# Graph attention and experts on one core: the exponential of a query tile as one operation over 2048 keys instead of two over 1024

## The chip, the cores and the metric

The kernel runs on one core of one Trainium2 chip. The metric is device time in microseconds (us) from one launch; lower is better. Engines are named as the profile names them: PE (TensorE matmul), PEld (its weight loads), DVE (VectorE), ACT (ScalarE), POOL (GpSimd), SP (the queue that issues most DMAs).

## What is computed

A graph attention layer with 8 heads over 2048 nodes, then a mixture of experts; all in float32. The change touches the attention alone, which is, cut to what matters:

```
adj     = maximum(adjacency, eye(2048))
keys    = einsum('nj,hjk->hnk', layernorm(x), Wks)      # same for queries, values
atts    = einsum('hqk,hmk->hqm', queries, keys) / 8 - 1e16 * (1 - adj)
atts    = softmax(atts, axis=-1)                        # over 2048 keys
x       = x + einsum('hqm,hmk,hko->qo', atts, values, Wo)
...                                                     # experts follow
```

## The kernel before, in words

Attention is cut into 32 chunks, `m = 4 * head + quarter`. A chunk is 512 queries of one head: four query tiles (`TC = 4`) of 128 queries, each against all 2048 keys. The work is a software pipeline over steps `n` = 0 to 33. In step `n` the scores of chunk `n` are made, the probabilities of chunk `n-1` are transposed and multiplied by the values, and the output of chunk `n-2` is finished. `plan(n)` writes out by hand the order of one step; every engine walks through that same list and does its own part of each item:

- `S(t, half)`: PE makes the scores of query tile `t` against 1024 keys into one of two PSUM slots; DVE adds the mask, writes them to `pr`, takes their maximum (L624) and so frees the slot. After the second half DVE turns the maximum into `nbias` (L629).
- `X`: ACT takes the exponential in place in `pr`, with `nbias` as bias and a row sum (L531). Before, there are two per query tile, one for each 1024 keys.
- `P(k)`, for `k` = 0 to 7: PE transposes two key tiles `kt = 2k, 2k+1` of chunk `n-1`, four 128x128 transposes each, into PSUM `pt` (L481, a ring of 3). ACT copies each to `ph` (L536), DVE subtracts to get the rest `pl` (L635), and PE multiplies both with the values into `po` (L415, L416), three key tiles behind. The transposes of `kt` wait for `pl` of `kt-3`; those of `kt` = 0 wait for all exponentials of their chunk.
- `E`: PE does the last three products of the previous chunk, ACT copies `po` to `oh` (L539), DVE makes the rest `ol` (L644).
- `W`: PE projects with Wo, ACT scales by `rinv` (one over the row sum) into `y` (L549), POOL adds `y` to `xacc` (L368).
- `K`: PE makes keys and queries of the next head; ACT copies `kh` and `q` (L520, L521), DVE their rests. It stands in `P(6)` and `P(7)` of every fourth step (`n % 4 == 3`).

There are three sorts of step. In a regular step, two score items stand ahead of `E`, so the last of eight stands behind `P(5)`; its last tile's exponential comes behind `P(6)`. A late step (`n` = 1 and every `n % 4 == 0` up to 28) has no scores ahead, and its last exponential comes at its very end. A step with `K` is regular, with `K` behind `P(6)` and `P(7)`. Steps 2 to 5 are the body of a loop that runs 7 times; steps 0, 1 and 30 to 33 are written out. ACT's order comes from `scalar_plan(n)`, which puts an exponential behind each `P` item. In step 0 ACT also copies the value projections (`V`, L525) to `v_stage`, which lies in `pr`; four DMAs store it as `v_all`, and DVE's first score operation of step 1 waits for the last of them, since it overwrites that place.

Of the kernel before, what the change touches and what calls it, by code (L numbers as in the profile page):

```python
# [9 lines left out]
ALU = mybir.AluOpType  # L10
# [8 lines left out]
P = 128  # L19
# [9 lines left out]
def attention_block(nc, sem, xacc, stats, mv, ident, x, adj, Wks, Wqs, Wvs, Wo, rows):  # L29
# [14 lines left out]
    with ExitStack() as ctx:  # L44
        def sb(name, shape, dt=F32):
            return ctx.enter_context(nc.sbuf_tensor(name, shape, dt))
# [26 lines left out]
        epsc = sb("epsc", [P, 1])  # L73
        mx = sb("mx", [P, 2 * TC, 2])
        nbias = sb("nbias", [P, 2 * TC])
        rsum = sb("rsum", [P, 2, 2, TC])
        rinv = sb("rinv", [P, 2, TC])

        slots = [psum(f"slot{i}", [P, SLOT_W]) for i in range(2)]
# [40 lines left out]
        s_oh = sem("s_oh")  # L120
        s_ol = sem("s_ol")
        s_rinv = sem("s_rinv")
        s_rsum = sem("s_rsum")
        s_tick = sem("s_tick")
        s_diag = sem("s_diag")
        s_pool_tick = sem("s_pool_tick")
# [11 lines left out]
        def is_late(n):  # L138


            return n == 1 or 0 < n < LAST and n % NC == 0
# [31 lines left out]
        def scalar_plan(n):  # L173

            out_, scored = [], []
            for it in plan(n):
                if it[0] == "S":
                    if n == 0 and it[2] == 1:  # L180
                        scored += [("X", it[1], 0), ("X", it[1], 1)]
                    continue
                if it[0] == "V":
                    out_.append(it)
                    out_, scored = out_ + scored[:1], scored[1:]
                    continue
                out_, scored = out_ + scored, []
                out_.append(it + (0,) if it[0] == "W" else it)
                if it[0] == "P" and n < LAST and it[1] >= 2 * is_late(n):
                    at = it[1] - 2 * is_late(n)  # L190
                    out_.append(("X", at // 2, at % 2))
                if it[0] == "P" and ("W", 0) in out_ and ("W", 1) not in out_:
                    out_.append(("W", 1))
            out_ += scored + ([("X", TC - 1, 0), ("X", TC - 1, 1)] if is_late(n) else [])
            return out_ + [("W", 1)] * (("W", 0) in out_ and ("W", 1) not in out_)


# [9 lines left out]
        def per(d):  # L207

            return sum(FIRST <= k[0] < FIRST + BODY for k in d)


        PER = dict(copies=64, half_tile=2 * BODY * TC, slot=per(SLOT), buf=per(SLOT) // 2, hi=per(HI),
                   two_hi=2 * per(HI), kt=BODY * NT, tile=BODY * TC, chunk=BODY, y=2 * BODY, v=4, head=1,
                   head2=2, qk=32, wo=32)

# [164 lines left out]
        def _(pe):  # L380
# [41 lines left out]
            def step(n, off):  # L422
                for it in plan(n):
# [16 lines left out]
                    elif kind == "V":  # L440
                        t = it[1]
                        if t == 0:
                            pe.wait_ge(s_wv, 2)
                        if t >= WAYS:
                            pe.wait_ge(s_vcopied, t - WAYS + 1)
                        nodes = slice(t * P, (t + 1) * P)
                        for j in range(J):
                            cols = slice(j * H * DK, (j + 1) * H * DK)
                            last = triple(pts[t % WAYS][:, :], xhT[:, j, nodes], xlT[:, j, nodes],
                                          wvh[:, cols], wvl[:, cols], j == 0, j == J - 1)  # L450
                        last.then_inc(s_vall, 1)
                    elif kind == "S":
                        _, t, half = it
                        o = slot(n, it, 0, off)
                        if t == 0 and half == 0 and n % NC == 0:

                            for a in range(2):
                                k = SLOT[max(n - 1, 0), ("K", a), 0]
                                pe.wait_ge(s_free[k % 2], k // 2 + 1 + off["buf"])
                            pe.wait_ge(s_copied, 64 * (n // NC + 1) + off["copies"])  # L460
                        first = n % NC * CQ + t * P
                        qt = q[:, first:first + P]
                        for b in range(2):
                            cols = slice((2 * half + b) * CQ, (2 * half + b + 1) * CQ)
                            pe.matmul(o[:, b * CQ:(b + 1) * CQ], qt, kh[:, cols], start=True, stop=False)  # L465
                            last = pe.matmul(o[:, b * CQ:(b + 1) * CQ], qt, kl[:, cols], start=False, stop=True)  # L466
                        last.then_inc(s_slot, 1)
                    elif kind == "P":
                        m = n - 1
                        for kt in (2 * it[1], 2 * it[1] + 1):  # L470
                            g = m * NT + kt
                            if kt == 0:
                                if m == 0:
                                    pe.wait_ge(s_vcopied, NT)
                                pe.wait_ge(s_prob, 2 * TC * n + off["half_tile"])
                                if m >= 1:
                                    pe.wait_ge(s_pl, g + off["kt"])
                            elif kt >= WAYS:
                                pe.wait_ge(s_pl, g - WAYS + 1 + off["kt"])
                            for t in range(TC):  # L480
                                last = pe.transpose(pts[kt % WAYS][:, t * P:(t + 1) * P],  # L481
                                                    pr[:, m % 2 * TC + t, kt * P:(kt + 1) * P], ident[:, :])
                            last.then_inc(s_pt, 1)
                            if kt >= LAG:
                                times_v(m, kt - LAG, off)
                    elif kind == "E":
                        for kt in range(NT - LAG, NT):
                            times_v(n - 2, kt, off)
                    elif kind == "W":
                        m = n - 2  # L490
                        o = slot(n, it, 0, off)
                        pe.wait_ge(s_ol, m + 1 + off["chunk"])
                        if m % NC == 0:
                            pe.wait_ge(s_wo, 2 * (m // NC + 1) + off["head2"])
                        for t in range(TC):
                            cols = slice(t * P, (t + 1) * P)
                            last = triple(o[:, t * D:(t + 1) * D], oh[:, cols], ol[:, cols], woh[:, :], wol[:, :], True, True)
                        last.then_inc(s_slot, 1)
                        if m % NC == NC - 1:
                            pe.wait_ge(s_slot, SLOT[n, it, 0] + 1 + off["slot"])  # L500
                            pe.sem_inc(s_wo_used)

            attention(pe, step, ("slot", "buf", "kt", "half_tile", "chunk", "v", "head2", "copies"))

        @block.scalar
        def _(act):
# [7 lines left out]
            def step(n, off):  # L514
                for it in scalar_plan(n):
# [9 lines left out]
                        act.activation(v_stage[:, :, t, :], pts[t % WAYS][:, :].rearrange("p (h k) -> p h k", k=DK),  # L525
                                       ACT.Copy).then_inc(s_vcopied, 1)
                    elif kind == "X":
                        _, t, half = it
                        i, cols = n % 2 * TC + t, slice(half * SLOT_W, (half + 1) * SLOT_W)
                        act.wait_ge(s_max, n * TC + t + 1 + off["tile"])  # L530
                        act.activation(pr[:, i, cols], pr[:, i, cols], ACT.Exp, bias=nbias[:, i:i + 1], scale=EXP_SCALE,  # L531
                                       accum_out=rsum[:, n % 2, half, t:t + 1]).then_inc(s_prob, 1)
                    elif kind == "P":
                        for kt in (2 * it[1], 2 * it[1] + 1):
                            act.wait_ge(s_pt, (n - 1) * NT + kt + 1 + off["kt"])
# [22 lines left out]
        def _(dve):  # L558
# [39 lines left out]
            def step(n, off):  # L598
                for it in plan(n):
# [31 lines left out]
                    elif kind == "P":  # L631
                        m = n - 1
                        for kt in (2 * it[1], 2 * it[1] + 1):
                            dve.wait_ge(s_ph, m * NT + kt + 1 + off["kt"])
                            dve.tensor_tensor(pl[:, kt % RING, :], pts[kt % WAYS][:, :], f32(ph[:, kt % RING, :]), ALU.subtract).then_inc(s_pl, 1)  # L635
                            if kt == 0:

                                dve.tensor_tensor(rinv[:, m % 2, :], rsum[:, m % 2, 0, :], rsum[:, m % 2, 1, :], ALU.add).then_inc(s_rsum, 1)
                            if kt == 1:
                                dve.wait_ge(s_rsum, m + 1 + off["chunk"])  # L640
                                dve.reciprocal(rinv[:, m % 2, :], rinv[:, m % 2, :]).then_inc(s_rinv, 1)
                    elif kind == "E":
                        dve.wait_ge(s_oh, n - 1 + off["chunk"])
                        dve.tensor_tensor(ol[:, :], po[:, :], f32(oh[:, :]), ALU.subtract).then_inc(s_ol, 1)  # L644

            attention(dve, step, ("slot", "buf", "kt", "chunk", "hi", "two_hi"))


            dve.wait_ge(s_add, 2 * (LAST - 1))
# [626 lines left out]
```

## Time and profile before

| | |
|---|---|
| Time of 3 runs | 1188.78 to 1190.01 us, median 1189.46 |
| Profiled execution | span 1190.1 us; the highest of the runs is 1190.01 |
| Busy share of the span | PE 87%, PEld 71%, DVE 79%, ACT 65%, POOL 21% |
| Stretch of steps 2 to 33 | about 107 to 904 us |

The busy share is an average over the attention and the experts; a busy PE is not PE at its peak, since the ends of matmuls are modelled. What counts in a pipeline like this is, at each place, which wait ends last.

### The profile page before, as it was taken

How to read it: one execution, taken by the hardware profiler on the slowest of the kernel's cores; microseconds unless marked ns; L12 is line 12 of the kernel's file. 1: busy time of each engine (PE TensorE's matmuls, PEld its weight loads, DVE VectorE, ACT ScalarE, POOL GpSimd, SP SyncE). 2: the span in 40 equal slices, each digit the busy share in tenths (PEclk: the TensorE clock that was granted, in tenths of full speed). 3: DMA queues.
4: the chain of work that ended last, by engine and by line, in shares of the span. 5: the costliest groups of instructions: out<-in, count | busy, mean ns of one | idle time of the engine just before them, and what ended most of it. 6: DMA issues, size and time to landing. Idle time of an engine off the chain costs nothing. (4 is left out here: it accounts for less than half of the span.)

```text
span 1190.1 us, 20177 instructions
## 1 busy us (share of the span) xinstructions
PE 1034.9 (87%) x5668; PEld 841.1 (71%) x5669; DVE 938.5 (79%) x1916; ACT 770.8 (65%) x1450; POOL 247.5 (21%) x291
## 2 busy tenths in 40 slices
PE   3779999999999999999999999999996885999910
PEld 2668877778787877778777877877885653777710
DVE  7579978888797888888798888878886484888833
ACT  1458878787787878778787877878874332444400
POOL 3120112002111200211020021102002364112155
PEclk9899999999999999999999999999998687999965
DMA  9990010010001001000100010010002982233234
GB/s 152 150 333 12 1 42 22 1 36 22 6 0 36 27 1 33 22 8 0 36 27 1 20 29 14 0 36 9 1 1 58 259 291 90 88 101 101 84 112 122
DMA packets 51022, 70.84 MB, mean 60 GB/s; under 512 B 11856, under 2 KB 41232, under 8 KB 50704
## 3 DMA queue, kind: packets, MB, share of 16 engines
q1 hardware_dynamic: 43472, 51.33, 15.2%
q0 software_dynamic: 7488, 18.88, 7.3%
q14 instruction: 47, 0.39, 0.1%
q8 instruction: 15, 0.25, 0.1%
HBM read 51.32 MB, written 23.07 MB: 63 GB/s over the span
## 5 line engine op out<-in xcount | busy, mean ns | idle before, releaser
L635 DVE TENSOR_TENSOR pl<-pt,ph 128x512 fp32r<-128x512 f32 x512 | 333.3, 684 | 61.0 <-ACT ph L536 59.6
L624 DVE CUSTOM_DVE_ANT_0 pr<-slot,mask 128x1024 f32<-128x1024 f32 x256 | 309.4, 1217 | 42.3 <-issue 27.2
L536 ACT ACTIVATE ph<-pt 128x512 fp32r<-128x512 f32 x512 | 292.9, 598 | 70.6 <-PE pt L481 55.8
L481 PE MATMUL pt<-ident,pr 128*128 128x128 f32 x2048 | 300.3, 274 | 27.4 <-DVE pl L635 19.7
L531 ACT ACTIVATE pr<-pr,nbias 128x1024 f32<-128x1024 f32 x256 | 294.1, 1149 | 37.5 <-DVE nbias L629 37.3
L481 PEld LDWEIGHTS pt<-ident,pr 128*128 128x128 f32 x2048 | 249.3, 141 | 89.7 <-DVE pl L635 23.8
L415 PE MATMUL po<-ph,v 128*128 128x512 f32 x512 | 236.7, 462 | 2.3 <-PE slot L397 2.0
L465 PE MATMUL slot<-kh,q 128*128 128x512 f32 x512 | 204.9, 400 | 20.0 <-DVE mx L624 13.5
L368 POOL TENSOR_TENSOR xacc<-xacc,y 128x512 f32<-128x512 f32 x64 | 82.8, 1294 | 620.8 <-ACT y L549 620.8
L466 PE MATMUL slot<-kl,q 128*128 128x512 f32 x512 | 201.7, 394 | 0.0
L416 PE MATMUL po<-pl,v 128*128 128x512 f32 x512 | 201.4, 393 | 0.0
L465 PEld LDWEIGHTS slot<-kh,q 128*128 128x128 f32 x512 | 96.4, 188 | 46.7 <-DVE mx L624 19.2
L466 PEld LDWEIGHTS slot<-kl,q 128*128 128x128 f32 x512 | 96.5, 188 | 20.7
L415 PEld LDWEIGHTS po<-ph,v 128*128 128x128 f32 x512 | 97.0, 190 | 9.9 <-DVE pl L635 6.4
L416 PEld LDWEIGHTS po<-pl,v 128*128 128x128 f32 x512 | 97.9, 191 | 3.5
L980 PE MATMUL ps_h<-w,xT 128*128 (+1 forms) x256 | 97.9, 507 | 0.0
L1027 ACT ACTIVATE sg<-gg,acts 128x192 f32<-128x192 f32 x64 | 29.1, 455 | 88.9 <-DVE gg L1204 88.9
L549 ACT ACTIVATE y<-slot,rinv 128x256 f32<-128x256 f32 x128 | 53.4, 469 | 26.7 <-PE slot L397 24.9
L998 PE MATMUL ps_y<-w,teT 96*128 (+1 forms) x256 | 67.7, 388 | 0.0
L980 PEld LDWEIGHTS ps_h<-w,xT 128*128 128x128 f32 x256 | 45.7, 199 | 18.4 <-issue 2.5
L1194 DVE TENSOR_TENSOR hb<-ps_h,b 128x384 f32<-128x384 f32 x64 | 35.6, 556 | 23.1 <-PE ps_h L980 22.8
L531 ACT ACTIVATION_READ_ACCUMULATOR pr<-pr,nbias 128x1 f32 x256 | 49.8, 194 | 0.0
(156 smaller groups left out, 1178.2 us busy)
## 6 DMA issues: line engine op xcount, KB each, us to landing
expert_rows<-y SPq DMA_DIRECT2D x1, 6144.0 KB, 36.9
w<-in_L_ffn_expert_w_dram SPq DMA_DIRECT2D x16, 384.0 KB, 10.3
xin<-expert_rows SPq DMA_DIRECT2D x48, 128.0 KB, 2.1
expert_results<-yo POOLq DMA_DIRECT2D x48, 128.0 KB, 2.0
mask<-in_adj_dram POOLq DMA_DIRECT2D x4, 1024.0 KB, 28.3
kh<-kh SPq DMA_DIRECT2D x16, 256.0 KB, 3.4
kl<-kl SPq DMA_DIRECT2D x16, 256.0 KB, 3.1
v_all<-pr SPq DMA_DIRECT2D x4, 1024.0 KB, 10.4
```

The lines of the kernel that those rows point to most:

```text
L368: pool.tensor_tensor(xt, xt, y[:, :, :], ALU.add).then_inc(s_add, 1)
L415: pe.matmul(po[:, :], v[:, kt, :], ph[:, kt % RING, :], start=(kt == 0), stop=False)
L416: last = pe.matmul(po[:, :], v[:, kt, :], pl[:, kt % RING, :], start=False, stop=(kt == NT - 1))
L465: pe.matmul(o[:, b * CQ:(b + 1) * CQ], qt, kh[:, cols], start=True, stop=False)
L466: last = pe.matmul(o[:, b * CQ:(b + 1) * CQ], qt, kl[:, cols], start=False, stop=True)
L481: last = pe.transpose(pts[kt % WAYS][:, t * P:(t + 1) * P], pr[:, m % 2 * TC + t, kt * P:(kt + 1) * P], ident[:, :])
L531: act.activation(pr[:, i, cols], pr[:, i, cols], ACT.Exp, bias=nbias[:, i:i + 1], scale=EXP_SCALE, accum_out=rsum[:, n % 2, half, t:t + 1] ...
L536: act.activation(ph[:, kt % RING, :], pts[kt % WAYS][:, :], ACT.Copy).then_inc(s_ph, 1)
L624: dve.tensor_tensor_reduce(pr[:, i, cols], slots[k % 2][:, :], mask[:, qt, cols], 1.0, -3.0e38, ALU.add, ALU.max, mx[:, i, half:half + 1]) ...
L635: dve.tensor_tensor(pl[:, kt % RING, :], pts[kt % WAYS][:, :], f32(ph[:, kt % RING, :]), ALU.subtract).then_inc(s_pl, 1)
L980: last = pe.matmul(ps_h[b][:, 0:HID], xT[:, b, j, :], w1[:, e, j, :], start=(j == 0), stop=(j == J - 1))
L998: last = pe.matmul(ps_y[b][:, 0:D], teT[:, b, j, :], w2[:, e, j, :], start=(j == 0), stop=(j == JI - 1))
```

## The change

The two exponentials of a query tile become one over 2048 keys. The row sum then has one value in place of two, so DVE's addition of the two sums goes, and the reciprocal stands where the addition stood. `scalar_plan` puts the one exponential where the first half stood. Semaphore `s_prob` counts one per tile in place of two.

```diff
-        rsum = sb("rsum", [P, 2, 2, TC])
+        rsum = sb("rsum", [P, 2, TC])
...
                     if n == 0 and it[2] == 1:
-                        scored += [("X", it[1], 0), ("X", it[1], 1)]
+                        scored += [("X", it[1])]
...
                     at = it[1] - 2 * is_late(n)
-                    out_.append(("X", at // 2, at % 2))
+                    out_ += [("X", at // 2)] if at % 2 == 0 else []
...
-            out_ += scored + ([("X", TC - 1, 0), ("X", TC - 1, 1)] if is_late(n) else [])
+            out_ += scored + ([("X", TC - 1)] if is_late(n) else [])
...
-                                pe.wait_ge(s_prob, 2 * TC * n + off["half_tile"])
+                                pe.wait_ge(s_prob, TC * n + off["tile"])
...
-                        act.activation(pr[:, i, cols], pr[:, i, cols], ACT.Exp, bias=nbias[:, i:i + 1], scale=EXP_SCALE,
-                                       accum_out=rsum[:, n % 2, half, t:t + 1]).then_inc(s_prob, 1)
+                        act.activation(pr[:, i, :], pr[:, i, :], ACT.Exp, bias=nbias[:, i:i + 1], scale=EXP_SCALE,
+                                       accum_out=rsum[:, n % 2, t:t + 1]).then_inc(s_prob, 1)
...
                             if kt == 0:
-
-                                dve.tensor_tensor(rinv[:, m % 2, :], rsum[:, m % 2, 0, :], rsum[:, m % 2, 1, :], ALU.add).then_inc(s_rsum, 1)
-                            if kt == 1:
-                                dve.wait_ge(s_rsum, m + 1 + off["chunk"])
-                                dve.reciprocal(rinv[:, m % 2, :], rinv[:, m % 2, :]).then_inc(s_rinv, 1)
+                                dve.wait_ge(s_prob, TC * n + off["tile"])
+                                dve.reciprocal(rinv[:, m % 2, :], rsum[:, m % 2, :]).then_inc(s_rinv, 1)
```

The order on ACT at the end of a regular step (here step 2, from `P(6)` on), before; L536 is the copy of a transposed key tile, L531 the exponential of the last query tile, L539 the first operation of the next step:

```order
100 L536 ACTIVATE ph<-pt0 128x512
101 L535 REGISTER_ALU
102 L536 ACTIVATE ph<-pt1 128x512
103 L530 REGISTER_ALU
104 L531 ACTIVATE pr,rsum<-pr,nbias 128x1024
105 L535 REGISTER_ALU
106 L536 ACTIVATE ph<-pt2 128x512
107 L535 REGISTER_ALU
108 L536 ACTIVATE ph<-pt0 128x512
109 L531 ACTIVATE pr,rsum<-pr,nbias 128x1024
110 L538 REGISTER_ALU
111 L539 ACTIVATE oh<-po 128x512
```

The same place with the change (its lines are one lower):

```order
93 L534 REGISTER_ALU
94 L535 ACTIVATE ph<-pt1 128x512
95 L529 REGISTER_ALU
96 L530 ACTIVATE pr,rsum<-pr,nbias 128x2048
97 L534 REGISTER_ALU
98 L535 ACTIVATE ph<-pt2 128x512
99 L534 REGISTER_ALU
100 L535 ACTIVATE ph<-pt0 128x512
101 L537 REGISTER_ALU
102 L538 ACTIVATE oh<-po 128x512
```

The second half has moved from behind the last two copies (`kt` = 14 and 15) to ahead of them.

The end of step 0 on ACT, before; L525 is the copy of a value projection, and the last of them is that of node tile 15:

```order
32 L525 ACTIVATE pr<-pt2 128x8x64
33 L531 ACTIVATE pr,rsum<-pr,nbias 128x1024
34 L525 ACTIVATE pr<-pt0 128x8x64
35 L531 ACTIVATE pr,rsum<-pr,nbias 128x1024 x2
36 L536 ACTIVATE ph<-pt0 128x512
```

And with the change:

```order
30 L524 ACTIVATE pr<-pt2 128x8x64
31 L530 ACTIVATE pr,rsum<-pr,nbias 128x2048
32 L524 ACTIVATE pr<-pt0 128x8x64
33 L535 ACTIVATE ph<-pt0 128x512
```

Here the last copy now stands behind the exponential of query tile 3; before, it stood behind the second half of tile 2.

## Rows read from the trace of the kernel before

**Rows 1.** Windows: busy us (and instructions) of PE, PEld, DVE, ACT, POOL; PE clock; DMA.

```profile
106.80:903.90 797.10, 761.70 (x4468) 638.01 (x4468) 674.09 (x1215) 638.76 (x1161) 121.08 (x116) 1.00 0.07 16
```

**Rows 2.** Waits of PE and PEld in that stretch: us in total, times, longest.

```profile
PE pt L481 <- DVE pl L635: 19.7, 15, 1.8
PE slot L465 <- DVE mx L624: 10.6, 13, 1.2
...
PEld pt L481 <- ACT pr L531: 4.1, 8, 0.6
```

**Rows 3.** Groups of ACT there: count | busy us, mean ns | idle before.

```profile
L536 ACT ACTIVATE ph<-pt 128x512 fp32r<-128x512 f32 x496 | 283.5, 598 | 65.4 <-PE pt L481 50.8 <-ACT y L549 5.1
L531 ACT ACTIVATE pr<-pr,nbias 128x1024 f32<-128x1024 f32 x240 | 275.8, 1149 | 30.0 <-DVE nbias L629 29.8
...
L520 ACT ACTIVATE kh<-slot 64x1024 fp32r<-64x1024 f32 x14 | 14.3, 1022 | 13.2 <-PE slot L397 13.2
```

**Rows 4.** Timeline of ACT, end of step 6, start of 7: start us, us, what.

```profile
441.24 1.14 ACT L531 ACTIVATE pr<-pr,nbias 128x1024 f32<-128x1024 f32 x1
...
442.37 1.07 ACT L536 ACTIVATE ph<-pt 128x512 fp32r<-128x512 f32 x2
```

**Rows 5.** Timeline of DVE over the same boundary of steps.

```profile
440.82 0.21 DVE L629 TENSOR_SCALAR nbias<-mx 128x1 f32<-128x1 f32 x1
440.95 1.28 DVE L635 TENSOR_TENSOR pl<-pt,ph 128x512 fp32r<-128x512 f32 x2
442.99 1.29 DVE L635 TENSOR_TENSOR pl<-pt,ph 128x512 fp32r<-128x512 f32 x2 [0.76 <-ACT ph L536]
444.19 1.22 DVE L624 CUSTOM_DVE_ANT_0 pr<-slot,mask 128x1024 f32<-128x1024 f32 x1
...
445.33 1.22 DVE L624 CUSTOM_DVE_ANT_0 pr<-slot,mask 128x1024 f32<-128x1024 f32 x1
...
446.60 0.21 DVE L629 TENSOR_SCALAR nbias<-mx 128x1 f32<-128x1 f32 x1
446.84 0.69 DVE L644 TENSOR_TENSOR ol<-po,oh 128x512 fp32r<-128x512 f32 x1
447.45 0.68 DVE L635 TENSOR_TENSOR pl<-pt,ph 128x512 fp32r<-128x512 f32 x1
```

**Rows 6.** Timeline of PE: transposes of `kt` = 2 and 3 in step 7.

```profile
447.81 1.04 PE L481 MATMUL pt<-ident,pr 128*128 128x128 f32 x8
```

**Rows 7.** Timeline of PE at the loop's edge, start of step 6.

```profile
423.32 0.60 PE L481 MATMUL pt<-ident,pr 128*128 128x128 f32 x4
424.96 0.66 PE L481 MATMUL pt<-ident,pr 128*128 128x128 f32 x4 [1.04 <-DVE pl L635]
```

**Rows 8.** Timeline of DVE at that edge.

```profile
421.00 1.23 DVE L624 CUSTOM_DVE_ANT_0 pr<-slot,mask 128x1024 f32<-128x1024 f32 x1 [2.61 <-issue]
...
424.22 0.68 DVE L635 TENSOR_TENSOR pl<-pt,ph 128x512 fp32r<-128x512 f32 x1
```

**Rows 9.** Timeline of ACT and of PE, end of late step 8.

```profile
500.30 1.14 ACT L531 ACTIVATE pr<-pr,nbias 128x1024 f32<-128x1024 f32 x1
...
501.12 0.39 PE L416 MATMUL po<-pl,v 128*128 128x512 f32 x1
501.58 1.09 PE L481 MATMUL pt<-ident,pr 128*128 128x128 f32 x8
```

**Rows 10.** Timeline of ACT, `K` in step 7.

```profile
467.13 1.02 ACT L520 ACTIVATE kh<-slot 64x1024 fp32r<-64x1024 f32 x1 [1.48 <-PE slot L397]
```

**Rows 11.** Timeline of ACT at the end of step 0.

```profile
74.49 0.58 ACT L525 ACTIVATE pr<-pt 128x512 f32<-128x512 f32 x1
76.58 1.15 ACT L531 ACTIVATE pr<-pr,nbias 128x1024 f32<-128x1024 f32 x1 [1.51 <-DVE nbias L629]
```

**Rows 12.** Timeline of DVE, first score operation of step 1; windows (GB/s last).

```profile
86.37 1.23 DVE L624 CUSTOM_DVE_ANT_0 pr<-slot,mask 128x1024 f32<-128x1024 f32 x1 [2.48 <-DMA v_all<-pr]
...
84.00:85.00 1.00, 1.00 (x8) 0.83 (x7) 0.00 (x0) 0.00 (x0) 0.00 (x0) 1.00 1.02 339
```

More of the change, by code:

```diff
@@ L122, in attention_block @@
         s_rinv = sem("s_rinv")
-        s_rsum = sem("s_rsum")
         s_tick = sem("s_tick")
@@ L209, in per @@
             return sum(FIRST <= k[0] < FIRST + BODY for k in d)
-        PER = dict(copies=64, half_tile=2 * BODY * TC, slot=per(SLOT), buf=per(SLOT) // 2, hi=per(HI),
+        PER = dict(copies=64, slot=per(SLOT), buf=per(SLOT) // 2, hi=per(HI),
                    two_hi=2 * per(HI), kt=BODY * NT, tile=BODY * TC, chunk=BODY, y=2 * BODY, v=4, head=1,
@@ L501, in step @@
                             pe.sem_inc(s_wo_used)
-            attention(pe, step, ("slot", "buf", "kt", "half_tile", "chunk", "v", "head2", "copies"))
+            attention(pe, step, ("slot", "buf", "kt", "tile", "chunk", "v", "head2", "copies"))
         @block.scalar
@@ L527, in step @@
                     elif kind == "X":
-                        _, t, half = it
-                        i, cols = n % 2 * TC + t, slice(half * SLOT_W, (half + 1) * SLOT_W)
+                        _, t = it
+                        i = n % 2 * TC + t
                         act.wait_ge(s_max, n * TC + t + 1 + off["tile"])
-                        act.activation(pr[:, i, cols], pr[:, i, cols], ACT.Exp, bias=nbias[:, i:i + 1], scale=EXP_SCALE,
-                                       accum_out=rsum[:, n % 2, half, t:t + 1]).then_inc(s_prob, 1)
+                        act.activation(pr[:, i, :], pr[:, i, :], ACT.Exp, bias=nbias[:, i:i + 1], scale=EXP_SCALE,
+                                       accum_out=rsum[:, n % 2, t:t + 1]).then_inc(s_prob, 1)
                     elif kind == "P":
@@ L644, in step @@
                         dve.tensor_tensor(ol[:, :], po[:, :], f32(oh[:, :]), ALU.subtract).then_inc(s_ol, 1)
-            attention(dve, step, ("slot", "buf", "kt", "chunk", "hi", "two_hi"))
+            attention(dve, step, ("slot", "buf", "kt", "tile", "chunk", "hi", "two_hi"))
             dve.wait_ge(s_add, 2 * (LAST - 1))
```

## The prediction

> **What bounds the kernel now.** I read the busy shares first, then the windows, the waits of PE, and last the timeline of one boundary between two steps. The change touches ACT, and the shares only say that all three compute engines are well used. The window over steps 2 to 33 says more [rows 1]: in 797.1 us PE is busy for 761.7, DVE for 674.1 and ACT for 638.8, at a granted clock of 1.00, the 2.4 GHz level. PE is the bound; ACT has 158 us to spare. So what ACT saves is worth nothing by itself: it counts only where PE waits for ACT, directly or through DVE. The waits of PE [rows 2] are 19.7 us in 15 pieces for a rest `pl` and 10.6 us in 13 pieces for DVE to free a score slot. For an exponential only the weight loads wait, 4.1 us in 8 pieces. The question is therefore what one long operation on ACT does to the `pl` that PE waits for.
>
> **The price of the one operation.** The trace has no exponential over 2048. One over 1024 takes 1149 ns, and the copies over 512 and 1024 elements take 598 and 1022 ns [rows 3]: 424 ns for 512 more, so 848 ns for 1024 more, and 1149 + 848 = 2.00 us for the whole. What stands behind a half exponential starts 442.37 - 441.24 = 1.13 us after it [rows 4]; behind the whole one it starts 1.13 + 0.85 = 1.98 us after. Two halves take 2.26. So ACT saves 0.28 us a tile, 36 us over 128 tiles, and whatever stood behind a first half and ahead of the second now comes 0.85 us later. Bounds for this 0.85: it can't be under the 0.85 of the elements unless the exponential's slope is below that of the copy, which no row suggests; it can't be over 1.13, where the fixed part would not be saved at all. I take 0.85.
> The Trainium skill (ScalarE: Activation LUTs, section "What ACT_TABLE_LOAD costs") gives 280 ns plus 0.833 ns an element for such an operation, by which the whole one would be an estimated 1.99 us. The skill (Perfetto Trace Analysis, section "Optimizing Scalar/DVE Operations") also has a rule that speaks against this change: where ACT isn't saturated but causes gaps on other engines, splitting its operations lets work finish sooner. By that rule, the trace would agree: ACT is at 80% of rows 1.
>
> **End of a regular step.** Here the 0.85 us matters. Behind `P(5)` there are no more scores on PE until the next step, and the copies of `kt` 14 and 15 now stand behind the whole exponential. Before, the half exponential starts at 441.24 and `pl` 14 on DVE at 442.99, after DVE was idle for 0.76 us for just this copy [rows 5]. So `pl` 14 moves by the full 0.85. From there DVE has no gap: `pl` 14, `pl` 15, two score operations (444.19, 445.33), the bias at 446.60, `ol` at 446.84, `pl` 0 at 447.45. The only slack is ahead of `ol`: an operation starts 0.13 us behind a bias (440.82 and 440.95), but `ol` started 0.24 behind; it waited 0.11 for `oh`. So `pl` 0 of the next step comes 0.85 - 0.11 = 0.74 later, at 448.19. PE's transposes of `kt` = 3 wait for it. From a place where they did wait, `pl` 0 at 424.22 [rows 8] and the transposes at 424.96 [rows 7], they start 0.74 us after it. That was 448.19 before and will be 448.93. PE by itself reaches them at 448.25: eight transposes take 1.04 us and four take 0.60 [rows 6, 7], so the second four start 0.44 after 447.81. The margin was 0.06, and PE now stands still for 448.93 - 448.25 = 0.68 us. Since PE is the bound, nothing gives this back; the engines then run on as before, all of them 0.7 us later.
>
> Which boundaries: steps with `n % 4 == 2` to the next, 8 of them, 8 x 0.68 = 5.4 us. From `n % 4 == 1` to `2` across the loop's edge, 6 of them: there DVE stands still for 2.61 us with the label issue before its first score operation [rows 8], which I read as the branch of the loop, behind `pl` 15; PE already waits 1.04 us at the transposes of `kt` = 3 [rows 7], so there is no margin, `ol` doesn't wait for `oh`, and all of the 0.85 comes through: 6 x 0.85 = 5.1. Step 29 to 30, the same without a branch: about 0.75. Step 31 to 32, where no scores follow and the product of `kt` = 14 waits for its `pl` directly: 0.85. Sum 12.1 us.
>
> **The middle of a step.** A whole exponential behind `P(0)`, `P(2)` and `P(4)` holds up the copies behind it by up to 0.85 us too. But each `P` there has a score item behind it (about 0.9 us of PE), and the transposes wait for the `pl` of three key tiles back. Walking step 7 through with these starts, DVE stays the later one only for `pl` 2 (0.4 us ahead of need) and elsewhere there is a microsecond; in compensation the place behind `P(3)` and `P(5)` has no exponential any more. I count nothing. If that cover were gone in one place of each step it would be some 0.3 us x 30 = 9 us; this goes into the risk.
>
> **Steps with `K`.** The last exponential now ends 0.85 us later than its first half did, but the next thing on ACT, `kh` at 467.13, had waited 1.48 us for PE [rows 10]. A cover of 1.48 is more than 0.85. Nothing is lost, and the second half between `P(7)` and the second `kh` goes; that `kh` waits for PE as well. Zero, 7 times.
>
> **End of a late step.** There both halves stand together at the end: the second starts at 500.30, the transposes of `kt` = 0 at 501.58, while PE's last product began at 501.12 and takes 0.23 until the next can start [rows 9], so PE was ready at 501.35. The whole exponential ends 0.28 earlier, which gives PE these 0.23 us. It is the wait of 8 pieces in rows 2. Gain 8 x 0.23 = 1.8 us.
>
> **The removed addition.** It stands behind `pl` 0 and ahead of `pl` 1, and the reciprocal takes that place; the sum goes from DVE behind `pl` 1. That is not on the path to `kt` = 3, which has `pl` 0. The reciprocal's new wait for the exponentials is over long before. Zero.
>
> **Step 0.** The last value copy stood at 74.49, ahead of the exponential of tile 3, which waited for its bias until 76.58 [rows 11]. Now it stands behind that: 76.58 + 1.98 = 78.56, so 4.07 us later. The last store of `v_all` waits for it, and DVE's first score operation of step 1 waits for the store (2.48 us, until 86.37) [rows 12]. But the store of 1 MB took from about 75.1 to 86.4, 11.3 us, where 1 MB at 339 GB/s is 3.1 us: some 8 us of this are a queue of earlier transfers, and the DMA engines are still full at 84 to 85 [rows 12]. A store issued 4.07 us later should still come to the end of that queue. I take +0.3; bounds 0 and 4.07.
>
> **Sum.** 12.1 - 1.8 + 0.3 = +10.6 us. The profiled execution's span is 1190.1, and the runs' median is 1189.46, 0.6 below; the difference goes onto the median: 1200.1 us, 0.9% slower.
>
> **Rivals.**
> 1. Hidden: the delay at the end of regular steps is taken up somewhere (DVE's score operations could start earlier than I think, or PE's wait is only a modelled one). For it: a margin exists at all. Against it: DVE has no gap from 442.99 to 447.45. It would leave -1.8 + 0.3, so 1188.0 us: no change by what a measurement of this kernel can tell (0.2%, 2.4 us).
> 2. Faster: the waits for the exponentials give back all of the 4.1 us of the weight loads, and the rest is hidden: 1185.4. It needs over 0.3 us from each of the eight late ends, where the row of PE gives 0.23, and no loss at the regular ones; it decides from 2.4 us. (If ACT were the bound, 36 us would come back; its 158 us of idle time speak against it.)
> 3. The branch absorbs: the 2.61 us at the loop's edge could be counted from something earlier than `pl` 15, such as the arrival of instructions, and then a later `pl` 15 is free there. 1200.1 - 5.1 = 1195.0.
> 4. More: the start isn't hidden (+3.8), or the whole exponential holds up the following by 1.13 instead of 0.85 (16 x 0.28 = 4.5), or the middle of a step pays: 1204 to 1209.
>
> **How the numbers follow.** Chances: the forecast with 1197 to 1203 0.48; the branch absorbs, 1193 to 1197 0.17; more 0.15; hidden 0.14; faster 0.06. Cases 1, 3 and 4 of slower add up to 0.80, no change to 0.14, faster to 0.06. For 8 in 10 the range leaves out the hidden and the faster case: 1193.0 to 1206.5.
>
> **What would show it.** Right: ACT's exponential near 2.0 us x128 and its busy time lower; DVE's idle time before `pl` at the end of a regular step grown from 0.76 to about 1.6; a new wait of PE for `pl` of about 0.7 us in the steps after `n % 4 == 2`, so that the 15 pieces of rows 2 become some 23 and their sum about 31 us; the wait of weight loads for the exponential gone from late ends; the first score operation of step 1 still near 86.4. Wrong: a start of step 1 near 90, a DVE gap at the loop's edge shorter than 2.6, waits within a step, or a granted clock under 1.00 in the attention, since PE now stands still more often (waits of 1.8 us have not lowered it so far).

## The result, and the profile after

The changed kernel takes 1203.14 us (median of 4 runs, 1200.22 to 1210.17) against 1189.74 for the kernel before (4 runs, 1188.78 to 1191.53): a ratio of 1.0122, 95% interval 1.0091 to 1.0153. A second set of runs gave 1202.68 against 1189.44, ratio 1.0110 (1.0092 to 1.0129). It is about 13 us, 1.1 to 1.2%, slower. Forecast was 1200.1 with a range of 1193.0 to 1206.5.

One plain correction to the section of rows: the steps that it calls 6, 7 and 8 are steps 14, 15 and 16. The loop body is steps 2 to 5, and the times belong to a turn two rounds later; each is the same item at the same place of its round, so the argument holds for every round.

The page of the changed kernel, engines and ACT's largest groups (line, engine, operation, shapes, count, then busy us and mean ns of one, then idle before):

```profile
span 1201.6 us, 19917 instructions
...
PE 1037.9 (86%) x5668; PEld 840.9 (70%) x5669; DVE 933.4 (78%) x1884; ACT 733.7 (61%) x1194; POOL 247.0 (21%) x291
...
L535 ACT ACTIVATE ph<-pt 128x512 fp32r<-128x512 f32 x512 | 288.9, 596 | 104.6 <-PE pt L480 99.3
...
L530 ACT ACTIVATE pr<-pr,nbias 128x2048 f32<-128x2048 f32 x128 | 256.5, 2004 | 52.5 <-DVE nbias L628 52.2
```

The change did what it says: ACT is busy 37 us less (770.8 before), and one exponential takes 2004 ns where 2.00 us were estimated. PE does the same work and the span is longer, so the time lies in waits. PE's waits over the same steps, which answer to [rows 2] (us in total, times, longest):

```profile
PE pt L480 <- DVE pl L634: 24.1, 24, 1.8
PE slot L464 <- DVE mx L623: 14.9, 13, 2.0
...
PE po L414 <- DVE pl L634: 1.2, 1, 1.2
```

```profile
PEld pt L480 <- ACT pr L530: 2.0, 8, 0.3
```

There are 24 waits for a rest `pl` where there were 15, 4.3 us more for a score slot, a new wait of 1.2 (at the end of step 31), and the weight loads' wait for the exponential is halved, where the prediction expected it gone. (A wait counts from the modelled end of the matmul ahead, so these sums are smaller than the time lost.)

The boundary of [rows 4 to 6] in the changed kernel, ACT:

```profile
444.70 0.60 ACT L535 ACTIVATE ph<-pt 128x512 fp32r<-128x512 f32 x1 [0.30 <-PE pt L480]
445.20 2.00 ACT L530 ACTIVATE pr<-pr,nbias 128x2048 f32<-128x2048 f32 x1
447.10 0.19 ACT L530 ACTIVATION_READ_ACCUMULATOR pr<-pr,nbias 128x1 f32 x1
447.19 1.07 ACT L535 ACTIVATE ph<-pt 128x512 fp32r<-128x512 f32 x2
450.17 0.60 ACT L538 ACTIVATE oh<-po 128x512 fp32r<-128x512 f32 x1 [1.91 <-PE po L415]
```

DVE there, and PE:

```profile
447.81 1.29 DVE L634 TENSOR_TENSOR pl<-pt,ph 128x512 fp32r<-128x512 f32 x2 [1.58 <-ACT ph L535]
449.01 1.21 DVE L623 CUSTOM_DVE_ANT_0 pr<-slot,mask 128x1024 f32<-128x1024 f32 x1
...
451.42 0.21 DVE L628 TENSOR_SCALAR nbias<-mx 128x1 f32<-128x1 f32 x1
451.55 0.68 DVE L640 TENSOR_TENSOR ol<-po,oh 128x512 fp32r<-128x512 f32 x1
452.15 0.68 DVE L634 TENSOR_TENSOR pl<-pt,ph 128x512 fp32r<-128x512 f32 x1
```

```profile
451.78 0.60 PE L480 MATMUL pt<-ident,pr 128*128 128x128 f32 x4
452.88 0.66 PE L480 MATMUL pt<-ident,pr 128*128 128x128 f32 x4 [0.50 <-DVE pl L634]
453.29 0.47 PE L414 MATMUL po<-ph,v 128*128 128x512 f32 x1
```

The last of these in the kernel before:

```profile
448.60 0.47 PE L415 MATMUL po<-ph,v 128*128 128x512 f32 x1
```

The exponential holds the copies of `kt` 14 and 15 for 1.99 us (445.20 to 447.19; 1.13 in [rows 4]). DVE waits 1.58 for them instead of 0.76, then has no gap through two score operations, bias and `ol` (now 0.13 behind the bias, so the slack ahead of it is used up), and `pl` 0 comes so late that the transposes of `kt` = 3 have a new wait. They start 0.73 us after `pl` 0, as taken from the loop's edge. Counted from the start of `oh` in the same step, they start at 2.71 us here and at 2.03 before, 0.68 later; the product behind them starts 0.41 behind their start here and 0.35 before (448.60 less 448.25), which adds 0.06.

At the loop's edge, DVE and PE [rows 7, 8]:

```profile
421.09 1.29 DVE L634 TENSOR_TENSOR pl<-pt,ph 128x512 fp32r<-128x512 f32 x2 [1.50 <-ACT ph L535]
424.97 1.23 DVE L623 CUSTOM_DVE_ANT_0 pr<-slot,mask 128x1024 f32<-128x1024 f32 x1 [2.59 <-issue]
```

```profile
426.26 0.50 PE L464 MATMUL slot<-kh,q 128*128 128x512 f32 x1 [1.96 <-DVE mx L623]
...
428.92 0.66 PE L480 MATMUL pt<-ident,pr 128*128 128x128 f32 x4 [1.03 <-DVE pl L634]
```

DVE's idle time of 2.6 us (the label issue) stands behind the later `pl` 15 and moves with it. PE loses the time at the first wait, for the slot (1.13 before), and not at `kt` = 3 (1.04 before).

**By steps.** The operation `oh` on ACT stands once in each step, so the distance from one `oh` to the next is a step's length. Summed by kind of step, in us more than in a second trace of the kernel before (the last run told of below), worked out from these starts:

| What | forecast | after | after, 2nd trace |
|---|---|---|---|
| up to the first `oh` (start, step 0) | +0.3 | +0.83 | -0.01 |
| `n % 4 == 2` to the next, 8 times | +5.4 | +6.0 | +6.0 |
| loop's edge, 6 times | +5.1 | +7.74 | +5.86 |
| of this, one edge with a stretch at half clock | 0 | 3.35 | 1.71 |
| step 29 to 30, and 31 to 32 | +1.6 | +1.8 | +1.8 |
| end of a late step, 8 times | -1.8 | -1.44 | -1.48 |
| late steps themselves, 7 times | 0 | +0.29 | +0.23 |
| sum to the last `oh` | 10.6 | 15.2 | 12.4 |

In the third row the five edges without such a stretch have 0.82 to 0.98 us each in the first trace and 0.79 to 0.88 in the second. In the second row step 31 is taken with 0.75, as in the others, and the rest of its length put to 31 to 32. Behind the last `oh`, where nothing was changed, the four traces take 284.4 to 287.0 us in no order of before and after, so whole times of single executions say less than these sums.

**The clock.** One edge of the first trace is longer by 3.4 us and not by 0.85. Windows around it (busy PE, PEld, DVE, ACT, POOL, then the granted clock, as a share of 2.4 GHz):

```profile
520.00:534.00 14.00, 12.14 (x71) 9.95 (x70) 9.40 (x17) 8.46 (x13) 1.81 (x3) 1.00 0.04 11
534.00:541.00 7.00, 6.30 (x24) 4.92 (x22) 5.64 (x11) 3.66 (x5) 0.00 (x0) 0.51 0.00 1
541.00:555.00 14.00, 14.00 (x89) 12.02 (x87) 11.50 (x21) 11.38 (x18) 2.58 (x2) 1.00 0.00 0
```

and PE at its beginning:

```profile
532.82 0.50 PE L464 MATMUL slot<-kh,q 128*128 128x512 f32 x1 [1.86 <-DVE mx L623]
...
535.49 1.12 PE L480 MATMUL pt<-ident,pr 128*128 128x128 f32 x4 [0.70 <-DVE pl L634]
```

PE waits 1.86 us for the slot and gets through four score products; in the transposes that follow, from 534 to 541, its clock is granted at the lower level of 1.2 GHz, and four transposes behind a wait take 1.12 us instead of 0.66. This costs 3.35 - 0.85 = 2.5 us. The granted clock in the attention was 1.00 before [rows 1], waits of 1.8 us included.

### The profile page after: what moved, and what is told of

The parts are those of the page before. It is cut to its first block and busy times, and to the rows that moved or that the text cites. A ratio compares the mean times of both kernels' runs of the same rounds, so it can differ in the third digit from the quotient of the medians.

```text
span 1201.6 us, 19917 instructions
## 1 busy us (share of the span) xinstructions
PE 1037.9 (86%) x5668; PEld 840.9 (70%) x5669; DVE 933.4 (78%) x1884; ACT 733.7 (61%) x1194; POOL 247.0 (21%) x291
## 3 DMA queue, kind: packets, MB, share of 16 engines
q1 hardware_dynamic: 43472, 51.33, 14.9%
## 5 line engine op out<-in xcount | busy, mean ns | idle before, releaser
L535 ACT ACTIVATE ph<-pt 128x512 fp32r<-128x512 f32 x512 | 288.9, 596 | 104.6 <-PE pt L480 99.3
L480 PE MATMUL pt<-ident,pr 128*128 128x128 f32 x2048 | 304.1, 275 | 31.1 <-DVE pl L634 24.1
L530 ACT ACTIVATE pr<-pr,nbias 128x2048 f32<-128x2048 f32 x128 | 256.5, 2004 | 52.5 <-DVE nbias L628 52.2
L905 POOL DMA_DIRECT2D expert_results<-yo x48 | 26.0, 542 | 114.0 <-DVE yo L1212 113.7
```

Source lines behind the costliest of these rows:

```text
L480: last = pe.transpose(pts[kt % WAYS][:, t * P:(t + 1) * P], pr[:, m % 2 * TC + t, kt * P:(kt + 1) * P], ident[:, :])
L530: act.activation(pr[:, i, :], pr[:, i, :], ACT.Exp, bias=nbias[:, i:i + 1], scale=EXP_SCALE, accum_out=rsum[:, n % 2, t:t + 1]).then_inc(s ...
L535: act.activation(ph[:, kt % RING, :], pts[kt % WAYS][:, :], ACT.Copy).then_inc(s_ph, 1)
```

## The experiments

Each ratio compares runs on one chip. The kernel before had 1189.84 us beside experiments 1 to 4, 1189.44 beside 5, 6, 8 and 9, and 1190.02 beside 7. What is given by steps is against the second trace of the kernel before (experiment 9), as in the table.

**1. The last tile in halves.** The kernel before, with tiles 0 to 2 whole:

```diff
+        WHOLE = {0, 1, 2}
...
-                    out_.append(("X", at // 2, at % 2))
+                    if at // 2 not in WHOLE:
+                        out_.append(("X", at // 2, at % 2))
+                    elif at % 2 == 0:
+                        out_.append(("X", at // 2, 2))
...
-                        i, cols = n % 2 * TC + t, slice(half * SLOT_W, (half + 1) * SLOT_W)
+                        i, cols = n % 2 * TC + t, slice(0, N) if half == 2 else slice(half * SLOT_W, (half + 1) * SLOT_W)
```

The lines left out fit the counts of the semaphores and put the sum of a whole exponential into the first of the two places for row sums, the other being set to zero once; DVE's addition of the two stays.

> Query tiles 0, 1 and 2 have one exponential over 2048 keys, placed as in the changed kernel; tile 3 keeps its two halves at the places of the kernel before (behind P(6) and behind P(7), or both at the end of a late step). So 96 of 128 tiles are whole, and only the one at the end of a step is not. Theory (the loss is the last exponential of a regular step, ahead of the copies of kt 14 and 15): 1189.7 + 0.4 for the start, about 1190, no change; the time to kt 3 of the next step as before; no half-clock stretch within the attention. Rival (a long operation on ACT anywhere holds up what is behind it, so the loss goes with the number of whole ones): three quarters of the loss of 13.4, about 1200.

Measured: 1192.88, ratio 1.0027 (1.0017 to 1.0036), +3.0 us. 96 of the 128 tiles are whole and most of the loss is gone, so the rival that counts whole ones (1200) falls. But 1190 was too low. By steps it has +0.14 us in each step with `n % 4 == 3` and +0.3 in each of the steps 30 and 31, some 0.75 in all at late steps and their ends, and 0.1 in all at the six edges. These come to 2.4 us; the rest of what the trace shows, 1.0 us, stands ahead of the first `oh`, and that start differs between executions of one kernel. The transposes of `kt` = 3 start 2.04 us behind `oh`, as before, and the granted clock stays at 1.00, both as expected. So the whole exponentials in the middle of a step are nearly covered, not fully; where in the step the 0.14 arises was not followed.

**2. Only the last tile whole.** The same edit with `WHOLE = {3}`:

> Only query tile 3 has one exponential over 2048 keys, placed as in the changed kernel (ahead of the copies of kt 14 and 15); tiles 0 to 2 keep their halves and places. Theory: the whole loss of the changed kernel, 1200 to 1203. Rival (loss by the number of whole exponentials): a quarter of it, 1193.

Measured: 1201.66, ratio 1.0104 (1.0087 to 1.0120), +11.8 us. A quarter of the whole exponentials makes nearly all of the loss. By steps: +0.75 us in each `n % 4 == 3`, +0.67 to +1.04 at the edges without a half-clock stretch, -0.28 at each late end; `kt` = 3 starts 2.70 us behind `oh`. DVE still adds the two row sums here, so the removed addition has no part in the loss. Its PE waits are close to the changed kernel's (24.1 in 24 and 14.9 in 13):

```profile
PE pt L486 <- DVE pl L641: 23.3, 23, 1.8
PE slot L470 <- DVE mx L630: 15.1, 14, 2.0
```

**3. The new order with the old halves.** Nothing whole, only the place:

```diff
-                    out_, scored = out_ + scored[:1], scored[1:]
+                    out_, scored = out_ + scored[:2], scored[2:]
...
-                    out_.append(("X", at // 2, at % 2))
+                    out_ += [("X", at // 2, 0), ("X", at // 2, 1)] if at % 2 == 0 else []
```

The first pair of lines does the same in step 0.

> The kernel before with its 256 half exponentials, but both halves of a tile stand together where the changed kernel has its one: only the order is changed, nothing is saved on ACT. Theory: the copies of kt 14 and 15 are held up by 1.13 us in place of 0.85, so the changed kernel's loss and 16 x 0.28 = 4.5 us more, and no gain at the late ends (1.4): 1203 + 5.9 = 1209, or more by stretches at half clock. Rival (the length of one operation is the cause, since others can't get between): about as before, 1190.

Measured: 1224.02, ratio 1.0287 (1.0271 to 1.0303), +34 us. The sign is the theory's and the size is not: 15 us more than 1209. The steps `n % 4 == 3` have +1.01 each, 0.26 more than the changed kernel, as expected from 0.28. The rest is elsewhere: late steps +0.46 each and the steps behind them +0.6 (expected nothing), the edges +1.4 to +3.6, and the start +1.4. In the late step 16 PE's wait for a slot is 0.99 us where it was 0.55. Inside a late step a delay of 1.13 us is thus not covered where 0.85 is, to about 0.03. That limit wasn't in my sum. Five of its six edges also have a stretch at half clock. So the one long operation is the cheaper way to have this order. Halves or whole, what stands ahead of the two copies sets the loss: with 1.13 us there (one half) none, with 1.99 (the whole) 0.75 us a step, with 2.26 (both halves) 1.01.

**4. Whole, but the last behind the copies.** The changed kernel, with the exponential of tile 3 behind `P(7)` in regular steps without `K`:

```diff
-                    out_ += [("X", at // 2)] if at % 2 == 0 else []
+                    late_last = not is_late(n) and not (n % NC == NC - 1 and n < LAST - 1)
+                    out_ += [("X", at // 2)] if (at % 2 == 0 and at < 6) or at == 6 + late_last else []
```

> The changed kernel, all exponentials whole, but in regular steps without K the last one stands behind P(7), that is behind the copies of kt 14 and 15, not ahead of them. Theory (the order at that place is the cause, not the length): the copies start as soon as PE has them, pl 14 comes some 0.7 us earlier than in the kernel before, PE's waits for kt 3 vanish at steps n%4==3, and at the loop's edge they shrink from about 2.2 to 1.5 if the 2.6 us of DVE there follow pl 15. Late ends keep their gain of 1.4: about 1189.7 - 1.4 - 4 = 1184, and 1188 if the 2.6 us don't follow. Rival (length is the cause): the 12 us stay, 1200 to 1203. Second rival: the transposes of kt 0 now wait for the last exponential; in the rows of before they start 446.00 and the exponential would end by 445.0, so this should cost nothing; if it does, PE shows waits for pr L530.

Measured: 1189.03, ratio 0.9993 (0.9984 to 1.0003). With all 128 whole the loss of 13 us is gone: the cause is that this one exponential stands ahead of the two copies, not that it is long. The time is not the 1184 of the theory: by steps -0.35 at each edge (not -0.7), -0.17 at each late end, +0.14 in `n % 4 == 3` and +0.7 in all in steps 30 to 32. At the edge to step 14, DVE in this trace:

```profile
415.31 0.69 DVE L635 TENSOR_TENSOR pl<-pt,ph 128x512 fp32r<-128x512 f32 x1 [0.22 <-ACT ph L536]
418.54 1.22 DVE L624 CUSTOM_DVE_ANT_0 pr<-slot,mask 128x1024 f32<-128x1024 f32 x1 [2.54 <-issue]
```

Counted from `oh`, `pl` 14 is 0.74 us earlier than before, but `pl` 15 ends only 0.42 earlier: its copy now waits for PE's transposes. The expectation had put the 0.7 on `pl` 15 too. The second rival is true in one place: the transposes of `kt` = 0 in step 32 wait for the exponential:

```profile
PE pt L481 <- ACT pr L531: 0.5, 1, 0.5
```

**5. The third one place later too.** Against the changed kernel:

```diff
-                    out_ += [("X", at // 2)] if at % 2 == 0 else []
+                    has_k = n % NC == NC - 1 and n < LAST - 1
+                    places = (0, 2, 4, 6) if is_late(n) else (0, 2, 5, 6) if has_k else (0, 2, 5, 7)
+                    out_ += [("X", places.index(at))] if at in places else []
```

> All exponentials whole; in regular steps the third stands behind P(5) in place of P(4) and the last behind P(7) in place of P(6) (behind P(6) where K follows). With the last one behind P(7) alone, the trace had -3.4 us against before at the last oh, of which +0.12 us in each of 8 steps (7, 11, ...) came from the third, which holds up the copies of kt 10 and 11. Theory: these 8 x 0.12 go, so 1 us less than that kernel: 1188.0 where that was 1189.0. Rival: the third behind P(5) holds up the copies of kt 12 and 13 instead and with them the rests at the end; then the same or more, 1189 to 1191.

Measured: 1187.78, ratio 0.9992 (0.9983 to 1.0001). By steps the `n % 4 == 3` keep +0.16, so the expected step failed: the third tile's exponential costs the same behind `P(5)`. The ratios of experiments 4 and 5 can't be told apart.

**6. Halves, only the last tile's moved.**

```diff
-                    out_.append(("X", at // 2, at % 2))
+                    later = not is_late(n) and not (n % NC == NC - 1 and n < LAST - 1)
+                    if at < 6 or not later:
+                        out_.append(("X", at // 2, at % 2))
+                    elif at == 7:
+                        out_ += [("X", 3, 0), ("X", 3, 1)]
```

> The kernel before with all its halves; only the two halves of tile 3 in regular steps without K both stand behind P(7), in place of behind P(6) and P(7). No exponential is whole. Theory (what counts is only what stands ahead of the copies of kt 14 and 15): as much as the same move gave with whole ones, without their gain of 1.4 at late ends and without their 0.12 in 8 steps: 0.57 us at each of 6 loop's edges and nothing at steps n%4==3, so -3.4 us by the trace, about 1186.4 to 1187. Rival (the gain came from the saved ACT time): no change, 1189.8.

Measured: 1187.27, ratio 0.9980 (0.9970 to 0.9990), -2.2 us. With no whole exponential at all, moving both halves behind the copies is a small gain, -0.32 us at each edge by steps where 0.57 was expected. ACT at the end of step 14:

```profile
439.24 0.60 ACT L540 ACTIVATE ph<-pt 128x512 fp32r<-128x512 f32 x1 [0.30 <-PE pt L485]
440.15 0.60 ACT L540 ACTIVATE ph<-pt 128x512 fp32r<-128x512 f32 x1 [0.30 <-PE pt L485]
440.64 1.15 ACT L535 ACTIVATE pr<-pr,nbias 128x1024 f32<-128x1024 f32 x1
```

The two copies wait for PE only, and the exponential comes behind them.

**7. The last tile whole, behind the copies.** Experiment 2 with the place of experiment 4:

```diff
-                    elif at % 2 == 0:
+                    elif at == (7 if not is_late(n) and not (n % NC == NC - 1 and n < LAST - 1) else 6):
                         out_.append(("X", at // 2, 2))
```

> Only query tile 3 has one exponential over 2048 keys, and in regular steps without K it stands behind P(7); tiles 0 to 2 keep their halves and places. It joins what gave something and leaves out what cost: the move behind the copies (1187.3 with halves), the gain of 0.2 us at 8 late ends, and no whole exponential of tile 2, which cost 0.13 us in 8 steps. Theory: 1187.3 - 1.5, about 1185.8, and by steps 0 at n%4==3 to 0, -0.2 at late ends, -0.5 at the edges. Rival (the gains don't add, since the loop's edge takes them up): 1187.3 or more.

Measured: 1185.29, ratio 0.9964 (0.9953 to 0.9976), -4.7 us, 0.4% faster than the kernel before, and 0.5 from what was expected: the gains add. By steps: 0.04 in `n % 4 == 3`, -0.29 at each late end, -0.29 at each edge. PE's waits:

```profile
PE pt L486 <- DVE pl L641: 19.5, 15, 1.8
PE slot L470 <- DVE mx L630: 7.7, 13, 0.8
```

The 15 pieces for `pl` are those of before, and the slot's wait is 2.9 us shorter than in [rows 2]. Part of these 2.9 is the slower edge of that first trace (experiment 9).

**8. The changed kernel again.**

> The changed kernel once more, with more rounds and a second trace. The first trace had 10.7 us by the eight, six and two ends of steps, and 2.7 us by one stretch of 6.8 us at half the clock just behind a loop's edge. Theory: the 10.7 us are in every execution, the stretches come and go, so the times spread from about 1200 up in steps of some 2 to 3 us and the median is about 1202; by steps, this trace shows the same 0.6 to 0.8 us again. Rival: the clock is the whole difference; then an execution without a stretch is as fast as before.

Measured: 1202.68 (1201.08 to 1204.16), the ratio given above. By steps the same, with one stretch at half clock behind the first edge, costing 1.71 - 0.83 = 0.9 us. Without it the sum to the last `oh` would be 11.5. The rival falls.

**9. The kernel before again.**

> The kernel before, traced a second time, to see what changes from one execution to the next. Between the two traces of before and after, the loop's edge cost 0.64 us more in place of 0.85, and there DVE's idle time was 2.34 to 2.59 us in the trace of after and 2.49 to 2.63 in that of before. If that idle time varies by execution, this trace shows another value than 2.6 at some edges, and its sum to the last oh differs from 903.9 by up to 6 x 0.2 = 1.2 us. If it belongs to the code, it shows 2.6 at all six.

Measured: 1189.32. DVE's idle time at the six edges is 2.38, 2.34, 2.45, 2.45, 2.33 and 2.33 us where it was 2.63, 2.62, 2.61, 2.49, 2.56 and 2.59, and the last `oh` stands 1.9 us earlier (1.2 of it at the edges, 0.5 at the start). So this idle time belongs to the execution too, not to the code alone. (The record doesn't say whether both traces are from one chip; but within single traces of other runs it also spans 0.2 us.) One edge of it:

```profile
415.96 1.29 DVE L635 TENSOR_TENSOR pl<-pt,ph 128x512 fp32r<-128x512 f32 x2 [0.67 <-ACT ph L536]
419.70 1.23 DVE L624 CUSTOM_DVE_ANT_0 pr<-slot,mask 128x1024 f32<-128x1024 f32 x1 [2.45 <-issue]
```

What stands in this idle time, in the same trace from 415.5 to 420.5 us, in 40 slices of 0.125 us (busy tenths of the DMA engines, then the queue: packets, MB, share):

```profile
DMA  0000000000000000200000000000000000002000
...
q14 instruction: 2, 0.02, 1.3%
```

The first packet of 8 KB, of the queue that the profile calls instruction, starts 0.29 us behind the end of `pl` 15 (417.25). At all 66 edges of the eleven traces such a packet starts 0.28 to 0.62 us behind `pl` 15, and the score operation 2.03 to 2.24 us behind the packet's start. In the first trace of before the packet starts 0.52 to 0.56 behind at five of six edges, in this one 0.28 to 0.30 at all: that is the difference of 0.2. That DVE waits for its next instructions there is inferred from this order; no run changed it.

## Why the prediction was right

- **Price of the long operation.** Right: 2004 ns against 2.00 us, and 1.99 us to what stands behind it against 1.98.
- **End of a regular step.** Right in mechanism, place and nearly in size: 0.75 us against 0.68. The chain is in the rows above link by link, and experiments 2 and 4 show it from both sides: with only that tile whole the loss is there, with only that tile moved it is gone. The delay of the transposes of `kt` = 3 is the forecast 0.68 itself (2.71 less 2.03 behind `oh`). The rest is the 0.06 by which the product behind them starts later once PE has stood still. It isn't the middle of the step, since experiment 2 has the same 0.75.
- **Loop's edge.** The size is right against a second trace of before (0.79 to 0.98 without a half-clock stretch, against 0.85). Against the first trace, on which the prediction rested, it is 0.54 to 0.86, because the idle time there was longer by 0.2. The place was off: the wait grew at the slot, not at `kt` = 3, where it stayed at 1.03; that is also why the waits for `pl` sum to 24.1 us and not to the 31 of the prediction. The rival that the branch absorbs the delay falls for a later `pl` 15, and nearly so for an earlier one: in experiments 4 to 7 `pl` 15 ends some 0.4 us earlier, counted from `oh`, the idle time behind it is 2.42 to 2.67 us, and the edges gain 0.15 to 0.45. The 0.1 us or so that doesn't follow is in the start of the instruction packet, 0.38 to 0.62 us behind `pl` 15 there.
- **Middle of a step.** Counted as nothing; experiment 1 shows 0.14 us in each step `n % 4 == 3` and 2.4 us in all behind the first `oh` for 96 whole tiles. It is small at 0.85 and large at 1.13, as experiment 3 shows for late steps, so the cover was thin. In the changed kernel this can't be seen apart from the ends of steps.
- **Late ends.** Mechanism right, the size 1.4 to 1.5 instead of 1.8 us. The weight loads' wait for the exponential went from 4.1 to 2.0 us and not to nothing. (The 0.23 in the prediction is the distance between the starts of two products, 500.89 and 501.12; [rows 9] shows the 0.39 that one takes.)
- **Step 0.** Right. The last value copy went from 74.49 to 77.64, and DVE's first score operation stands at 85.89, before it was 86.37 [rows 12]; the second traces have 85.03 after and 85.91 before. The later store is hidden.

```profile
77.64 0.58 ACT L524 ACTIVATE pr<-pt 128x512 f32<-128x512 f32 x1
```

```profile
85.89 1.23 DVE L623 CUSTOM_DVE_ANT_0 pr<-slot,mask 128x1024 f32<-128x1024 f32 x1 [2.59 <-DMA v_all<-pr]
```

- **What the sum lacked.** The clock. I wrote that the waits so far had not lowered it, and gave it no price. A granted clock under 1.00 stood among its signs of being wrong, and it came. It makes 2.5 and 0.9 us in the two traces. Without it they have 12.7 and 11.5 us to the last `oh` against a second trace of before, of which the start, different in every execution, is +0.8 and 0; the terms that the change sets come to 11.9 and 11.5 against 10.3. So the sum holds to 1.6 us. The first median, 1203.14, is 3.0 above the forecast; the range allowed for that, but by other causes (the start, 1.13 for 0.85, the middle of a step), and the clock was not one of them. That one of the eight runs, 1200.22, lies at the forecast shows nothing, since it has no trace.

The Trainium skill's rule that splitting an operation of an unsaturated ACT can let others finish sooner (Perfetto Trace Analysis, "Optimizing Scalar/DVE Operations") gave the right sign here. Experiment 4 narrows it: the long operation costs nothing to speak of (0.9993) once it stands behind the short ones that others wait for.

## What to carry to other kernels

On an engine that isn't the bound, ask of each operation what stands behind it and who waits for that; merging two operations moves the second one forward past whatever stood between them. Price the delay along the chain until an engine with a gap takes it up, and look first at the end of a step, where there is no other work to cover it. If the merged operation can stand behind the short ones, it may keep its saving; a copy that PE waits for goes first.

## What the runs showed of the hardware

- DVE's idle time at a loop's edge was 2.31 to 2.67 us at the 66 edges of the eleven traces, and differed between two executions of the same program by about 0.2 us an edge, 1.2 us in all. At each, a packet of the instruction queue started in it, and DVE's next operation 2.03 to 2.24 us behind the packet's start.
- PE's four transposes behind a wait took 0.66 us instead of 0.60, and the next product started 0.41 instead of 0.35 us behind their start: standing still cost 0.06 us beyond the wait.
- From the first `oh` to the last, the granted clock stayed at 1.00 in both traces of before and in those of experiments 1, 4, 5, 6 and 7. It fell to the lower level at one loop's edge in each of the traces of after, of its second execution and of experiment 2, and at five of six edges in that of experiment 3. PE's wait for the slot at the edges was 0.5 to 1.2 us in the seven traces without a fall. In the four with one it was 1.67 to 2.00. The eight falls came 0.4 to 1.2 us behind the end of waits of 1.86 to 2.00 us; three other edges with waits of 1.96 and 1.97, and the thirteen with 1.67 to 1.84, had none. A stretch cost 0.5 to 2.5 us. That the wait is the cause is inferred from this order; no run changed the wait at one edge alone. The Trainium skill (TensorE: Matmul & The Clock Gate, Part 1) says that the clock depends on how busy PE has been of late; the falls behind long waits are in line with it, though a wait of the same length didn't always bring one.
